# A perceiver kernel on one core: the first loop's prologue makes the queries at once and leaves the left-over tokens and the scan's weights to the first two steps

## What was changed

The load of the bias rows goes first in the queue, and the first four groups' x (`xT`) fourth. In the prologue TensorE makes the queries right behind `m_qk`, in the second half of the Gram products' buffer, and ScalarE copies them out. The second half of the key bias is a copy of the first instead of being made again. The left-over tokens' work moves into class `Left`, called in the main loop: products, squares, cubes and their normalisation in step 0, the transposes and the copies to `ks_all` in step 1. The store of their values and the eight broadcast loads into `kv_all` stand behind the loads of step 0 instead of ahead of them; the product of `kv_all` with `ks_all` moves from the end of step 0 to the end of step 1, behind the scan's weights. Scratch that lay in the queries' tile lies in `delta` and `dx`.

```diff
...
-    left_T = qT[:, 0, 0:DC * P].rearrange("p (c n) -> p c n", c=DC)
-    kst = qT[:, 1, 0:DC * P].rearrange("p (c n) -> p c n", c=DC)
-    qsum, ls, lr = (qT[:, 1, DC * P + 4 * k:DC * P + 4 * k + 4] for k in range(3))
+    left_T = delta[0][:, 0:DC * P].rearrange("p (c n) -> p c n", c=DC)
+    kst = delta[1][:, 0:DC * P].rearrange("p (c n) -> p c n", c=DC)
+    qsum, ls, lr = (dx[:, 4 * k:4 * k + 4] for k in range(3))
+    ps_p = v["ps_kv"][1][:, 1, :]
...
     with nc.Block() as block:
         @block.sync
         def _(sp):
+            sp.dma_start(yg[:, 0:2, 0:TS].rearrange("p c n -> p (c n)"), a["h_rows"].partition_broadcast(P)).then_inc(in_rows, 16)
             sp.dma_start(wqT, a["h_wqT"]).then_inc(in_qk, 16)
             sp.dma_start(wkT, a["h_wkT"]).then_inc(in_qk, 16)
-            sp.dma_start(yg[:, 0:2, 0:TS].rearrange("p c n -> p (c n)"), a["h_rows"].partition_broadcast(P)).then_inc(in_rows, 16)
+            sp.dma_start(xT[:, :, :], a["h_xT"][0]).then_inc(S["xT_in"], 16)
             sp.dma_start(w_k[:, :, :], a["L1_xattn_Wk"].rearrange("(c p) n -> p c n", p=P)).then_inc(in_k, 16)
             sp.dma_start(wv1[:, :, :], a["L1_xattn_Wv"].rearrange("(c p) n -> p c n", p=P)).then_inc(in_k, 16)
             sp.dma_start(left_T, a["h_leftT"]).then_inc(in_k, 16)
             sp.dma_start(cols[:, :], a["h_cols"]).then_inc(in_cols, 16)
             sp.dma_start(ident[:, :], a["c_ident"]).then_inc(in_cols, 16)
-            sp.dma_start(xT[:, :, :], a["h_xT"][0]).then_inc(S["xT_in"], 16)
...
-            sp.wait_ge(s_act, 7)
-            with nc.allow_non_contiguous_dma(reason="the left tokens' values, sixteen at a time"):
-                sp.dma_start(vleft.rearrange("h b c d -> b c h d"),
-                             vl.rearrange("p (c h d) -> p c h d", c=DC, h=HH)).then_inc(s_left, 16)
...
         @block.tensor
         def _(pe):
...
-            pe.wait_ge(s_dve, 2)
-            pe.wait_ge(s_set, 1)
-            pe.matmul(ps_m[:, 0:D], ones_b[0:3, :], kbias[0:3, 0, :], start=True, stop=False)
-            for dc in range(DC):
-                last = pe.matmul(ps_m[:, 0:D], left_T[:, dc, :], w_k[:, dc, :], start=False, stop=(dc == DC - 1))
-            for dc in range(DC):
-                last = pe.matmul(ps_m[:, D:2 * D], left_T[:, dc, :], wv1[:, dc, :], start=(dc == 0), stop=(dc == DC - 1))
-            last.then_inc(s_pe, 1)
-            pe.wait_ge(s_dve, 4)
-            for c in range(DC):
-                last = pe.transpose(ps_c2[:, c * P:(c + 1) * P], kl_n[:, c * P:(c + 1) * P], ident[:, :])
-            last.then_inc(s_pe, 1)
+            pe.wait_ge(s_act, 3)
+            pe.wait_ge(S["xT_in"], 16)
+            for ec in range(DC):
+                if ec:
+                    pe.wait_ge(S["pj_act"], ec)
+                for dc in range(DC):
+                    last = pe.matmul(ps_p, m_qk[:, dc, ec * P:(ec + 1) * P], xT[:, dc, :], start=(dc == 0), stop=(dc == DC - 1))
+                last.then_inc(S["pj_full"], 1)
         @block.scalar
         def _(act):
...
-            act.wait_ge(s_dve, 3)
-            act.activation(kl2, kl, ACT.Square, accum_out=ls[:, 0:1]).then_inc(s_act, 1)
-            act.wait_ge(s_pool, 1)
-            act.activation(kl_j, kl3, ACT.Square, accum_out=ls[:, 1:2]).then_inc(s_act, 1)
-            act.wait_ge(in_cols, 32)
-            act.activation(a_neg, a_neg, ACT.Exp).then_inc(s_act, 1)
             act.wait_ge(s_pe, 1)
             act.activation(m_qk[:, :, :], ps_s[:, :].rearrange("p (c n) -> p c n", c=DC), ACT.Copy).then_inc(s_act, 1)
-            act.wait_ge(s_pe, 2)
-            act.activation(vl, ps_m[:, D:2 * D], ACT.Copy).then_inc(s_act, 1)
+            for ec in range(DC):
+                act.wait_ge(S["pj_full"], ec + 1)
+                act.activation(qT[:, ec, :], ps_p, ACT.Copy).then_inc(S["pj_act"], 1)
         @block.vector
         def _(dve):
...
             dve.wait_ge(in_cols, 32)
-            for j in range(2):
-                link(dve.tensor_scalar(kbias[:, j, :], hi_b, ident[:, 0:1], None, ALU.mult))
-                for k, piece in ((1, mid_b), (2, lo_b)):
-                    link(dve.scalar_tensor_tensor(out=kbias[:, j, :], in0=piece, scalar=ident[:, k:k + 1], in1=kbias[:, j, :],
-                                                  op0=ALU.mult, op1=ALU.add))
+            link(dve.tensor_scalar(kbias[:, 0, :], hi_b, ident[:, 0:1], None, ALU.mult))
+            for k, piece in ((1, mid_b), (2, lo_b)):
+                link(dve.scalar_tensor_tensor(out=kbias[:, 0, :], in0=piece, scalar=ident[:, k:k + 1], in1=kbias[:, 0, :],
+                                              op0=ALU.mult, op1=ALU.add))
+            dve.tensor_copy(kbias[:, 1, :], kbias[:, 0, :])
             dve.wait_ge(in_k, 48)
             dve.tensor_tensor(w_k[:, :, :], w_k[:, :, :], isp[:, :].unsqueeze(1).broadcast_to([P, DC, D]), ALU.mult).then_inc(s_dve, 1)
-            dve.wait_ge(s_pe, 2)
-            dve.tensor_tensor(kl, ps_m[:, 0:D], epi[:, :], ALU.max).then_inc(s_dve, 1)
             dve.tensor_copy(bout[:, :], rows[:, 3, :])
...
+    v["left"] = Left(locals(), sem("left_steps"))
+class Left:
+    def __init__(self, own, own_steps):
...
+        self.bank, self.turned = own["ps_s"], own["ps_t"]
+        self.s_own = own_steps
+    def store(self, sp, nc):
+        sp.wait_ge(self.s_act, 6)
+        with nc.allow_non_contiguous_dma(reason="the left tokens' values, sixteen at a time"):
+            sp.dma_start(self.vleft.rearrange("h b c d -> b c h d"),
+                         self.vl.rearrange("p (c h d) -> p c h d", c=DC, h=HH)).then_inc(self.s_left, 16)
+        sp.wait_ge(self.s_left, 16)
+    def products(self, pe):
+        pe.wait_ge(self.s_set, 1)
+        pe.wait_ge(self.in_k, 48)
+        pe.wait_ge(self.s_dve, 2)
+        pe.matmul(self.bank[:, 0:D], self.ones_b[0:3, :], self.kbias[0:3, 0, :], start=True, stop=False)
+        for dc in range(DC):
+            pe.matmul(self.bank[:, 0:D], self.left_T[:, dc, :], self.w_k[:, dc, :], start=False, stop=(dc == DC - 1))
+        for dc in range(DC):
+            last = pe.matmul(self.bank[:, D:2 * D], self.left_T[:, dc, :], self.wv1[:, dc, :], start=(dc == 0), stop=(dc == DC - 1))
+        last.then_inc(self.s_pe, 1)
+    def turns(self, pe):
+        pe.wait_ge(self.s_dve, 4)
+        for c in range(DC):
+            last = pe.transpose(self.turned[:, c * P:(c + 1) * P], self.kl_n[:, c * P:(c + 1) * P], self.ident[:, :])
+        last.then_inc(self.s_pe, 1)
+    def squares(self, act):
+        act.wait_ge(self.s_dve, 3)
+        act.activation(self.kl2, self.kl, ACT.Square, accum_out=self.ls[:, 0:1]).then_inc(self.s_act, 1)
+        act.wait_ge(self.s_pool, 1)
+        act.activation(self.kl_j, self.kl3, ACT.Square, accum_out=self.ls[:, 1:2]).then_inc(self.s_act, 1)
+        act.wait_ge(self.s_pe, 2)
+        act.activation(self.vl, self.bank[:, D:2 * D], ACT.Copy).then_inc(self.s_act, 1)
+    def decays(self, act):
+        act.wait_ge(self.in_cols, 32)
+        act.activation(self.a_neg, self.a_neg, ACT.Exp).then_inc(self.s_act, 1)
+    def cubes(self, pool):
+        pool.wait_ge(self.s_set, 1)
+        pool.wait_ge(self.s_act, 4)
+        pool.tensor_tensor(self.kl3, self.kl, self.kl2, ALU.mult).then_inc(self.s_pool, 1)
+        pool.wait_ge(self.s_act, 5)
+        pool.tensor_tensor(self.lr[:, 0:2], self.ls[:, 0:2], self.roots[:, 3:5], ALU.pow).then_inc(self.s_pool, 1)
+    def keys(self, dve):
+        dve.wait_ge(self.s_pe, 2)
+        dve.tensor_tensor(self.kl, self.bank[:, 0:D], self.epi[:, :], ALU.max).then_inc(self.s_dve, 1)
+    def normalised(self, dve):
+        dve.wait_ge(self.s_pool, 2)
+        dve.tensor_tensor(self.lr[:, 2:3], self.lr[:, 0:1], self.lr[:, 1:2], ALU.mult).then_inc(self.s_own, 1)
+        dve.wait_ge(self.s_own, 1)
+        dve.tensor_scalar(self.kl_n, self.kl3, self.lr[:, 2:3], None, ALU.mult).then_inc(self.s_dve, 1)
+    def sums(self, dve):
+        dve.wait_ge(self.s_pe, 3)
+        dve.tensor_copy(self.kst, self.turned[:, 0:DC * P].rearrange("p (c n) -> p c n", c=DC)).then_inc(self.s_own, 1)
+        dve.wait_ge(self.s_own, 2)
+        dve.tensor_copy(self.ks_all[:, :, :], self.kst.rearrange("p c b -> p b c")).then_inc(self.s_own, 1)
+        dve.wait_ge(self.s_own, 3)
+    def weights(self, dve):
+        dve.wait_ge(self.s_act, 7)
+        dve.tensor_scalar(self.a_neg, self.a_neg, -1.0, None, ALU.mult)
+        dve.tensor_tensor(self.w_st, self.w_st, self.c0.unsqueeze(1).broadcast_to([P, CB, NST]), ALU.mult).then_inc(self.s_own, 1)
+        dve.wait_ge(self.s_own, 4)
+        dve.tensor_scalar(self.w_st, self.w_st, 0.5, None, ALU.mult)
+        dve.tensor_scalar(self.d_vec, self.d_vec, 0.5, None, ALU.mult).then_inc(self.s_own, 1)
+        dve.wait_ge(self.s_own, 5)
+        dve.tensor_tensor(self.db_x[:, :], self.d_vec, self.b_x, ALU.mult)
+        dve.tensor_scalar(self.b_gh, self.b_gh, 0.5, None, ALU.mult).then_inc(self.s_own, 1)
+        dve.wait_ge(self.s_own, 6)
...
```

(44 more changed lines are left out.)

## What the kernel has to compute

```python
# first loop
x = x + _L0_xattn_ref(ctx_1024, _layernorm(x), wq, wk, wv)      # attention of x's tokens over the 257 context tokens
x = x + _L0_attn_ref(_layernorm(x), W_in, ..., D_vec)           # selective scan over 32 tokens, 512 channels, 16 states
# second loop
x = x + _L0_ffn_ref(_layernorm(x), ...)
x = x + _L1_xattn_ref(_layernorm(x), ctx_1024, ctx_1024, Wq, bq, Wk, bk, Wv, bv, scale)
x = x + _L1_attn_ref(...)
x = x + _L1_ffn_ref(...)

def _focused_feature_map(x, scale):                              # of _L1_xattn's keys; scale is softplus(scale)
    x = (relu(x) + EPS) / scale
    x_norm = norm(x, axis=-1)
    xp = x ** 3
    return xp / norm(xp, axis=-1) * x_norm
k = _focused_feature_map(input_k @ Wk + bk, sp);  v = input_v @ Wv + bv
z = 1.0 / (einsum('bhic,bhc->bhi', q, k.sum(axis=2)) + EPS)
x = einsum('bhic,bhcd->bhid', q, einsum('bhjc,bhjd->bhcd', k, v)) * z
```

## Where the time went without the edit

| what | value |
|---|---|
| time, median of 3 runs | 1888.05 us (1888.03 to 1888.73) |
| profiled execution: own time / span of its records | 1889.07 us / 1887.3 us |
| PE busy | 1716.5 us, 91% of the span |
| DVE busy | 1519.5 us, 81% |
| ACT busy | 1500.6 us, 80% |
| POOL busy | 1199.8 us, 64% |
| PE busy, first of 40 slices (47.2 us) | 3 tenths |
| PE busy, slices 2 to 21 | 9 tenths or more each |
| moved in the first slice | 186 GB/s |

### Its profile

The page is one execution under the profiler, slowest core; times in us unless marked ns, Lnnn a source line. Parts: engine busy times, 40 slices in busy tenths (PEclk is TensorE's granted clock), DMA queues, the critical chain, the costliest instruction groups (busy, mean ns, idle before and its releaser), DMA issues. The chain is left out here.

```text
span 1887.3 us, 41978 instructions
## 1 busy us (share of the span) xinstructions
PE 1716.5 (91%) x14224; PEld 1174.3 (62%) x14255; DVE 1519.5 (81%) x2781; ACT 1500.6 (80%) x3463; POOL 1199.8 (64%) x1365
## 2 busy tenths in 40 slices
PE   3999999999999999999999885568999999999974
PEld 2666656666666666666666541446777777777752
DVE  3438998998998988989989998836788888888853
ACT  2559998988988998989989987324778888888864
POOL 0445765766766766667657745237777887887852
PEclk8999999999999999999999996769999999999976
DMA  6421212213113122131121220000000000000000
GB/s 186 144 96 59 96 49 71 96 48 96 71 48 118 48 77 90 49 108 58 54 101 48 70 91 18 12 12 10 13 15 14 17 14 14 17 14 14 14 8 12
DMA packets 48371, 103.20 MB, mean 55 GB/s; under 512 B 6384, under 2 KB 25072, under 8 KB 43376
## 3 DMA queue, kind: packets, MB, share of 16 engines
q1 hardware_dynamic: 48240, 101.57, 16.3%
HBM read 93.03 MB, written 8.52 MB: 54 GB/s over the span
## 5 line engine op out<-in xcount | busy, mean ns | idle before, releaser
L701 ACT ACTIVATE abuf<-delta,cols 128x496 f32<-128x496 f32 x512 | 333.3, 704 | 46.8 <-DVE yac L957 42.1
L872 POOL TENSOR_TENSOR yac<-yac,gP 128x1024 f32<-128x1024 f32 x128 | 301.8, 2358 | 92.8 <-ACT gP L710 91.4
L957 DVE TENSOR_TENSOR_SCAN gP<-abuf,ps_s 128x512 f32<-128x512 f32 x256 | 295.9, 1198 | 0.6 <-POOL yac L872 0.6
L518 PE MATMUL ps_kv<-w_k,cT 128*128 128x256 f32 x1024 | 255.2, 392 | 0.0
L530 PE MATMUL ps_kv<-kcube,cx 128*128 128x256 f32 x1024 | 242.0, 379 | 0.0
L530 PEld LDWEIGHTS ps_kv<-kcube,cx 128*128 128x128 f32 x1024 | 194.5, 190 | 40.0 <-issue 14.9
L518 PEld LDWEIGHTS ps_kv<-w_k,cT 128*128 128x128 f32 x1024 | 184.0, 189 | 48.9 <-issue 29.0
L590 PE MATMUL ps_kv<-hT,w_pT 128*128 128x512 f32 x384 | 191.7, 623 | 24.8 <-ACT delta L785 16.5
L862 POOL TENSOR_TENSOR kcube<-kcube,ksq 128x512 f32<-128x512 f32 x128 | 166.0, 1297 | 68.4 <-ACT ksq L723 68.4
L710 ACT ACTIVATE gP<-gP,cols 128x512 f32<-128x512 f32 x256 | 169.6, 713 | 0.0
L957 DVE TENSOR_TENSOR_SCAN gL<-abuf,ps_s 128x512 f32<-128x512 f32 x128 | 148.4, 1198 | 6.1 <-ACT abuf L701 5.8
(11 more groups left out here) (324 smaller groups left out, 4177.9 us busy)
## 6 DMA issues: line engine op xcount, KB each, us to landing
cT<-in_h_ctxT SPq DMA_DIRECT2D x32, 1028.0 KB, 7.0
cx<-in_ctx SPq DMA_DIRECT2D x32, 1024.0 KB, 5.6
xT<-in_h_xT SPq DMA_DIRECT2D x8, 512.0 KB, 4.1
xcur<-in_x SPq DMA_DIRECT2D x32, 128.0 KB, 2.0
x_mid<-xb SPq DMA_DIRECT2D x16, 256.0 KB, 3.9
x_c<-x_mid SPq DMA_DIRECT2D x32, 128.0 KB, 2.0
out<-y SPq DMA_DIRECT2D x32, 128.0 KB, 1.7
kv_all<-vleft SPq DMA_DIRECT2D x8, 256.0 KB, 11.0
```

Of the source, the lines that this page charges most:

```text
L518: last = pe.matmul(bank[:, j * D:(j + 1) * D], cT[G % 2][:, b, dc, j * P:(j + 1) * P], w_k[:, dc, :], start=False, stop=(dc == DC - 1), sk ...
L701: act.activation(abuf[q % 2][:, i, :].rearrange("p (b t) -> p b t", t=T)[:, :, 1:T], delta[J % 2][:, :].rearrange("p (b t) -> p b t", t=T) ...
L872: pool.tensor_tensor(yac[:, :, :], yac[:, :, :], pool_home(q)[:, :, :], ALU.add).then_inc(S["pacc_done"], 1)
L957: dve.tensor_tensor_scan(dst[:, i, :], abuf[q % 2][:, i, :], ps_u[:, :], 0.0, ALU.mult, ALU.add).then_inc(S["scan_done"], 1)
```

## Expected

No engine was taken to bound the prologue, one dependent chain; from step 1 TensorE runs almost without gaps. The gain, 18.7 - 3 - 0.5 + 2.7 - 2 = 15.9 us, gave 1872 us, range 1867.5 to 1877.

## Timing with the edit

Run time went down by 1.2%.

The changed kernel takes 1865.49 us (median of four runs, 1859.82 to 1868.39) beside 1888.2 us for the kernel before (1888.03 to 1888.73, four runs on the same chip). The ratio is 0.9876 with a 95% interval of 0.9848 to 0.9903: faster by 1.24%, or 22.7 us (18.3 to 28.7). The profiled execution was one of the four, of 1868.39 us with a span of 1866.6.

A forecast was written before the change was run, and what follows sets the result against it.

The forecast's parts named there:

- The prologue is one dependent chain and TensorE is idle in it: Prologue: no engine is the bound; from step 1 every microsecond of earlier start should reach the end, unless a step lengthens.
- First scores at 23.5 us, 18.7 sooner: Step 0: folding with queries and VectorE's key-weight chain both end near 22.5, so scores start at 23.5 instead of 42.2.
- a little sooner: Prologue: VectorE's chain to the key weights, which ended at 23.5 us, starts slightly earlier; no separate size given.
- the repeated bias work: Prologue: VectorE's chain to the key weights loses about a microsecond of it.
- The left-over products cost step 0 about 3 us: Step 0's TensorE stream: they took 4 us at granted clock 0.5 to 0.7, about 3 here, given back.
- The wait for step 1's context, 2.7 us, goes: Start of step 1: the context's load now stands ahead of the eight broadcasts, gaining 2.7 us.
- The transposes cost 0.5: Left-over tokens' transposes on TensorE: 0.5 us given back.
- VectorE's product of `kv_all` with `ks_all` at the end of step 1 another 2 us: End of step 1: the 4.4 us product delays the last keys' eviction and next normalisation, costing 2 us of TensorE.
- The strongest way to end slower: Step 1's context still lands near 59.5 us through shared transfer engines; moved work adds 2.5: 1890.5 us; chance of slower 0.03.

## Review

### Why the prediction was wrong

The forecast was 1872 us, 16 us less than before, with a range of 1867.5 to 1877. Measured were 1865.5 us, 22.7 less: the right direction, and out of the range by 2 us.

**The main cause of the gain** is that step 1 of the loop starts 22.4 us sooner (its scores at 37.15 us instead of 59.54). Two things had to come together for that. The first scores come 21.7 us sooner, mostly because the left-over tokens' chain through four engines no longer stands ahead of them: with the queries put back in the loop's block, and all else as changed, the first scores still came at 26.85 us, 15.3 sooner than before. Of the 21.7 us the queries' place is 6.4 and the bias rows' place 3.2; about 12 remain for the left-over chain and the shorter bias work, an estimate that assumes that these parts add up, since the left-over chain was not moved by itself. And step 1's context, 1 MB, no longer stands in the transfer queue behind the store and the eight broadcasts of the left-over values. With that order alone put back, the first scores stayed early (19.82 us), but TensorE then waited 14.77 us for the context, step 1 started at 51.39, the lead at step 4 fell from 20.8 to 2.5 us, and the kernel took 1884.05 us beside 1889.62 before. With the queries alone moved ahead, and the broadcasts left where they were, the first scores came 8.7 us sooner, the lead at step 4 was 0.5 us, and the time 1887.99 beside 1889.62.

The steps of the forecast, one by one:

- *The prologue is one dependent chain and TensorE is idle in it; from step 1 on TensorE has no gaps, so an earlier start reaches the end.* Right. From step 3 on the lead is 20.8 us, and at the end of the span it is 20.7.
- *First scores at 23.5 us, 18.7 sooner.* This is the step that failed. They came at 20.43, 21.74 sooner. The forecast let VectorE's chain to the key weights start "a little sooner" for the bias rows' load going first, but gave that next to nothing in the sum (an end at 23.5 us, less one for the bias work, is the 22.5 forecast); it started 2.93 us sooner (5.54 instead of 8.47 us), and both the folding and the key weights hang on that start. With the load put back to third place alone, VectorE started at 9.14, the first scores came at 23.64, 0.14 us from the forecast, and the kernel took 1872.03 us. The load's wait was in the trace before, and the chain it released was known to be serial: its 3 us should have been a term of their own. The rest of the step was right: the repeated bias work was worth 1.2 us, about 1 forecast, and the first scores came 1.0 us behind the end of that chain, as forecast.
- *The left-over products cost step 0 about 3 us.* Step 0 became 2.06 us longer, counted without the wait (16.72 us from its scores to step 1's, against 17.37 less 2.71). The products themselves took 2.2 instead of 4 us, at a granted clock of 1.00 instead of 0.50 to 0.71. TensorE had by then been at work since 8.5 us.
- *The wait for step 1's context, 2.7 us, goes.* Right, 2.71.
- *The transposes cost 0.5, and VectorE's product of `kv_all` with `ks_all` at the end of step 1 another 2 us.* Step 1 became 0.36 us longer and step 2 1.23 (24.35 instead of 23.12 us), 1.01 of it TensorE's wait for rows whose normalisation stood behind the 4.42 us product on VectorE. The mechanism was right, the size too large.
- *The strongest way to end slower: step 1's context still lands near 59.5 us.* It did not: its load went ahead of the broadcasts and landed at about 26 us, 11 before its use. Where that order was undone, the gain went that way: the lead at step 4 was 2.5 us.

The sum with the measured sizes is 21.74 - 2.06 + 2.71 - 0.36 - 1.23 = 20.8 us, against 15.9 forecast. Of the 4.9 us between them, 3.0 are the first scores, through VectorE's early start, and 1.9 are costs in steps 0 to 2 that were put too high. With 20.8 us the time would be 1867.4, just below the range; with the early start alone corrected it would have been near 1869, inside. The further 1.9 us, from 20.8 to the 22.7 by the medians, are not explained by the change. Both kernels spread over several us from run to run, the kernel before over 1881.4 to 1893.9 in 19 runs on one chip, and when the changed kernel was timed again the gain was 21.3 us. A systematic part of a few us, won after step 4, is not excluded by these intervals; neither trace of the changed kernel shows one (from step 4's scores to the end of the span 1755.9 us before, 1756.0 and 1755.5 after). Why the median fell 2 us outside the range and not at its edge stays open; it can be chance.

The Trainium skill's page "DMA: Bandwidth & Descriptors", in the section "Queues, rings and completion order", says that each transfer engine consumes the descriptors of a ring in their order. The traces are in line with this: the context issued behind the broadcasts landed at 51.4 us, 17.8 after its issue at 33.58, and the one issued ahead of them at 20.23 landed after 5.9.

### What to carry to other kernels

When a prologue is one chain, ask first which load releases it and put that one first in the queue: here one line's place was worth 3.2 us. Shortening the path to the first step is worth little unless the second step's data is also in time (here 2.5 us instead of 20.8 with the data late); look at the order of the transfer queue at that point, and put broadcasts with a late use behind loads with an early one. Work moved into steps bound by TensorE has its price there (here 3.65 us in three steps), part of it where a long VectorE instruction delays the normalisation that stands behind it (1.01 us of waiting behind a product of 4.42 us).

### What the runs showed of the hardware

The eight broadcasts kept the transfer engines as busy as plain loads did, while moving little more than a quarter of the bytes per time. Two windows of the changed kernel, the first of prologue loads, the second of broadcasts:

```profile
15.00:20.00 5.00, 3.65 (x7) 0.84 (x5) 4.31 (x12) 1.19 (x2) 0.00 (x0) 1.00 1.05 422
...
45.00:50.00 5.00, 5.00 (x25) 4.07 (x24) 1.16 (x2) 3.26 (x12) 2.41 (x3) 1.00 1.02 118
```

At 1.05 and 1.02 busy, 422 and 118 GB/s. At 118 GB/s the 2 MB of broadcasts take about 18 us (an estimate from this row), so that, sent from 29.12 us on, they would end near 47; the 1 MB load behind them landed at 51.4. What makes them slow was not tried.

An idle stretch of TensorE cost twice here. After the 14.8 us wait that the old queue order brought back, step 1's scores took 1.94 us instead of 1.07 and the keys' products 3.78 instead of 1.99, at a granted clock of 0.50, the lower level of 1.2 GHz, and step 1 took 4.1 us longer than in the changed kernel. After the 2.71 us wait of the kernel before, the same scores took 1.08 us, at a granted clock of 1.00.

The same program differed from run to run by up to 12.5 us on one chip (1881.4 to 1893.9 for the kernel before). Shorter runs mostly had the higher mean granted clock (0.959 in the changed kernel's run of 1868.39 us, 0.962 in that of 1859.82). Where in the program the difference arises is not shown: the two traces of the changed kernel are of runs of nearly equal time (1868.39 and 1867.73 us). One trace, with the queries put back, had a later part some 6 us shorter than the others'; it gained 5 of them from 1060 to 1362 us, around the change from the first loop to the second, at a granted clock of 0.88 there instead of 0.86. The Trainium skill's page "TensorE: Matmul & The Clock Gate", in its part on the clock gate, says that the gate's activity windows run freely and do not start with the kernel, so that the slow stretch at a start varies between runs. No run here shows whether that is the cause of this spread.
